# Fused value-output weights of a linear attention: 256-column matmuls with half copies, or one head at a time with whole copies

### What is the reference?

```
x = x + _L1_attn_ref(_layernorm(x), W_qkv, RF, W_out, b_out)
x = x + _L1_ffn_ref(_layernorm(x), ...)

# _L1_attn_ref, per head h:
phi_q, phi_k = relu(q @ RF), relu(k @ RF)
kv = jnp.einsum('bhnr,bhnd->bhrd', phi_k, v)
out = jnp.einsum('bhnr,bhrd->bhnd', phi_q, kv)
normalizer = jnp.einsum('bhnr,bhr->bhn', phi_q, phi_k.sum(axis=2))[..., None] + 1e-6
out = (out / normalizer).reshape(b, n, HEADS * DHEAD) @ W_out + b_out
```

### Which lines change?

Each head's part of `kvw` is its own matmul: its 64 columns of G as the stationary operand, 128 columns of `w_vo` moving, written to the rows of the output where the head belongs. Four pairs fill a bank, so that `kvw` takes two banks of the ring in place of four, and ScalarE copies each bank whole. `kvw_hi` and `kvw_lo` are made from `kvw` as before.

```diff
@@ RING
-        + [("kvw", n) for n in range(4)]
+        + [("kvw", n) for n in range(2)]
@@ READERS
-        ... "kvw": ((s_kva,), 8, 0, 0),
+        ... "kvw": ((s_kva,), 2, 0, 0),
@@ take_bank
-                        reads = 2 if kind0 == "kvw" else 1
-                        wait(pe, s, turn - lag, per, reads * (n0 - low_n + 1), per * NB)
+                        wait(pe, s, turn - lag, per, n0 - low_n + 1, per * NB)
@@ tensor, body
                     wait(pe, s_gtsb, b, 2, 2, 2 * NB)
-                    for n in range(4):
+                    for n in range(2):
                         bank = take_bank(pe, b, "kvw", n)
-                        for c in range(2):
-                            j = 2 * n + c
-                            last = pe.matmul(bank[:, 2 * D * c:2 * D * (c + 1)], gt_sb[:, j, :],
-                                             w_vo[:, 2 * j:2 * j + 2, :], start=True, stop=True)
+                        for c in range(4):
+                            j = 4 * n + c
+                            for i in range(2):
+                                rows = slice(HD1 * i, HD1 * (i + 1))
+                                last = pe.matmul(bank[rows, D * c:D * (c + 1)], gt_sb[:, j, rows],
+                                                 w_vo[:, 2 * j + i, :], start=True, stop=True)
                         last.then_inc(s_kv, 1)
@@ scalar, body
-                    for n in range(4):
-                        wait(act, s_kv, b, 4, n + 1, 4 * NB)
+                    for n in range(2):
+                        wait(act, s_kv, b, 2, n + 1, 2 * NB)
                         wait(act, s_kvl, b, 1, 0, NB)
-                        act.copy(kvw[0:HD1, 2 * n:2 * n + 2, :],
-                                 ps[0:HD1, ring_bank("kvw", n), :].rearrange("p (j i d) -> p j i d", j=2, i=2)
-                                 [:, :, 0, :]).then_inc(s_kva, 1)
-                        act.copy(kvw[HD1:P, 2 * n:2 * n + 2, :],
-                                 ps[HD1:P, ring_bank("kvw", n), :].rearrange("p (j i d) -> p j i d", j=2, i=2)
-                                 [:, :, 1, :]).then_inc(s_kva, 1)
+                        act.copy(kvw[:, 4 * n:4 * n + 4, :],
+                                 ps[:, ring_bank("kvw", n), :].rearrange("p (j d) -> p j d", j=4)).then_inc(s_kva, 1)
@@ scalar, before kvw_hi
-                    wait(act, s_kva, b, 8, 8, 8 * NB)
+                    wait(act, s_kva, b, 2, 2, 2 * NB)
```

More of the change, by code:

```diff
@@ L1267, in layer1 @@
         s_dn, s_xo, s_out = sem("c_dn"), sem("c_xo"), sem("c_out")
-        READERS = {"phi_k": ((s_k,), 8, 0, 0), "phi_q": ((s_q,), 8, 0, 0), "kvw": ((s_kva,), 8, 0, 0),
+        READERS = {"phi_k": ((s_k,), 8, 0, 0), "phi_q": ((s_q,), 8, 0, 0), "kvw": ((s_kva,), 2, 0, 0),
                    "inv": ((s_qn,), 8, 0, 0), "x3t": ((s_x3l,), 1, 0, -1), "x4t": ((s_x4l,), 1, 0, 1),
@@ L1563, in body @@
                         wait(act, s_gt, b, 2, i + 1, 2 * NB)
-                        wait(act, s_kv, b, 4, 0, 4 * NB)
+                        wait(act, s_kv, b, 2, 0, 2 * NB)
                         act.copy(gt_sb[:, 4 * i:4 * i + 4, :],
```

### Where does the old version spend its time?

The page is one execution under the profiler, slowest core; times in us unless marked ns, Lnnn a source line. Parts: engine busy times, 40 slices in busy tenths (PEclk is TensorE's granted clock), DMA queues, the critical chain, the costliest instruction groups (busy, mean ns, idle before and its releaser), DMA issues. The chain is left out here.

```text
span 2069.1 us, 42023 instructions
## 1 busy us (share of the span) xinstructions
PE 1924.0 (93%) x12407; PEld 1406.1 (68%) x12409; DVE 1444.7 (70%) x3427; ACT 1086.5 (53%) x2016; POOL 546.8 (26%) x597
## 2 busy tenths in 40 slices
PE   5999999999999999963999968999999999999996
PEld 3566656666666666542888856888888888778885
DVE  6778888787777778748965544666666666666655
ACT  1655666555566556542333325555555556555562
POOL 1222222222222222212620004333333333333311
PEclk9999999999999999986999988999999999999998
DMA  2340000000000000201532220000000000000000
GB/s 69 98 113 22 20 20 16 19 20 20 20 17 18 20 20 20 87 1 63 184 126 79 73 89 11 11 11 10 10 10 10 10 10 10 10 10 10 10 6 10
DMA packets 86465, 72.22 MB, mean 35 GB/s; under 512 B 10128, under 2 KB 72720, under 8 KB 86160
## 3 DMA queue, kind: packets, MB, share of 16 engines
q1 hardware_dynamic: 82320, 63.20, 10.8%
q0 software_dynamic: 4096, 8.40, 1.3%
HBM read 33.81 MB, written 20.97 MB: 26 GB/s over the span
## 5 line engine op out<-in xcount | busy, mean ns | idle before, releaser
L467 ACT ACTIVATE probs<-ps_b 128x512 f32<-128x512 f32 (+1 forms) x704 | 382.4, 560 | 327.7 <-PE ps_b L283 321.3
L525 DVE TENSOR_REDUCE neg_max<-ps_a 128x1 f32<-128x512 f32 (+3 forms) x704 | 422.0, 635 | 73.4 <-PE ps_a L274 73.2
L283 PE MATMUL ps_b<-q_pk,k_z 128*128 128x512 f32 (+3 forms) x1024 | 339.6, 383 | 2.0 <-ACT probs L467 1.9
L659 POOL TENSOR_SCALAR_AFFINE_SELECT probs<-probs 128x512 f32<-128x512 f32 x256 | 162.4, 635 | 641.8 <-ACT probs L467 641.8
L271 PE MATMUL ps_a<-k_z,q_pk 128*128 128x512 f32 (+1 forms) x704 | 291.3, 415 | 9.5 <-DMA k_z<-k_pk 6.1
L271 PEld LDWEIGHTS ps_a<-k_z,q_pk 128*128 128x128 f32 x704 | 134.5, 191 | 86.4 <-DVE neg_max L525 62.2
L299 PE MATMUL ps_o<-probs,v_pk 128*32 128x512 f32 (+3 forms) x2048 | 191.0, 445 | 0.0
L283 PEld LDWEIGHTS ps_b<-q_pk,k_z 128*128 128x128 f32 x1024 | 179.9, 196 | 8.7 <-ACT probs L467 7.1
L274 PE MATMUL ps_a<-mask_b,ident_b 128*128 128x128 bf16 (+2 forms) x704 | 179.4, 255 | 0.0
L274 PEld LDWEIGHTS ps_a<-mask_b,ident_b 128*128 128x128 bf16 x704 | 67.7, 96 | 126.0 <-issue 107.9
L1427 PE MATMUL ps<-xn,phi_k 128*128 128x130 f32 x1024 | 118.5, 276 | 0.0
(11 more groups left out here) (284 smaller groups left out, 4178.5 us busy)
## 6 DMA issues: line engine op xcount, KB each, us to landing
k_z<-k_pk SPq DMA_DIRECT2D x256, 64.0 KB, 2.0
x_sorted<-zeros SPq DMA_DIRECT2D x12, 512.0 KB, 4.8
x_in<-x_sorted SPq DMA_DIRECT2D x24, 256.0 KB, 2.8
y_sorted<-y_go SPq DMA_DIRECT2D x24, 256.0 KB, 2.3
w_gu<-in_w_gate SPq DMA_DIRECT2D x16, 256.0 KB, 2.8
w_gu<-in_w_up SPq DMA_DIRECT2D x16, 256.0 KB, 3.1
w_dn<-in_w_down SPq DMA_DIRECT2D x16, 256.0 KB
out<-x_res SPq DMA_DIRECT2D x16, 256.0 KB, 2.3
```

Source lines behind the costliest of these rows:

```text
L283: last = pe.matmul(ps_b[score_bank(B_BANKS, g, u)][:, h * n:(h + 1) * n], k_z[:, g, h0 + h, kb * P:(kb + 1) * P], q_pk[:, g, 0:n], start=( ...
L467: act.activation(probs[:, s % 2, h0:h0 + heads, 0:n], ps_b[score_bank(B_BANKS, g, u)][:, 0:heads * n].rearrange("p (h c) -> p h c", h=head ...
L525: dve.tensor_reduce(neg_max[:, ga % 2, s, h0:h0 + heads], ps_a[score_bank(A_BANKS, ga, u)][:, 0:heads * n].rearrange("p (h c) -> p h c", h ...
L659: pool.affine_select(out=diag, in_=diag, compare_op=ALU.is_ge, fill=0.0, base=0, pattern=[[0, GH], [-1, P]], channel_multiplier=1).then_in ...
```

### How long did it take before?

| what | value |
|---|---|
| time, median of 3 runs | 2074.74 us (2072.51 to 2076.98) |
| the profiled execution's own time | 2071.28 us |
| its span | 2069.1 us |
| TensorE, matmuls busy | 1924.0 us, 93% of the span |
| VectorE busy | 1444.7 us, 70% |
| ScalarE busy | 1086.5 us, 53% |
| GpSimd busy | 546.8 us, 26% |
| layer 1, from 1300 to 1900 us: TensorE busy | 594.63 of 600 us, at a granted clock of 1.00 |

### Did it help?

The kernel needs nearly the same time, 0.18% less.

| what | before | after |
|---|---|---|
| time, median of 22 runs each | 2075.02 us (2071.93 to 2077.21) | 2072.07 us (2069.36 to 2072.53) |
| ratio, 95% interval | | 0.9982 (0.9976 to 0.9989) |
| the profiled execution's own time | 2071.28 us | 2069.76 us |
| its span | 2069.1 us | 2067.6 us |

The kernel became faster by 0.18%, 2.95 us between the medians; the interval of the ratio stands for 2.3 to 5.0 us.

The account below looks back on a forecast made before the run. TensorE's work looks like the bound, but behind the changed matmuls a chain through the other engines ends last. `inv_half` 0.22 us earlier, times 16 turns, gives 3.5 us: from 2074.7 to 2071.2 us, range 2067.5 to 2075.0.

Parts of the forecast that it names:

- within 0.2%: Outcome for the whole kernel's time: a change of at most 0.2% either way, given chance 0.57.
- TensorE can keep almost nothing of what it saves: Behind the `kvw` stage: of 1.65 us saved a turn, almost nothing stays, as TensorE waits longer for the silu.
- the halves overlap in twos: `kvw` matmuls: 64-column halves in different output columns run overlapped, so the stage takes about 1.7 us, not 3.35.
- The way to slower: `kvw` matmuls: 64-column ones cost as much as full ones, 6.7 us; time about 2120 us; slower had chance 0.07.
- The term that was mis-sized: ScalarE's `inv_half` starts some 0.1 us after the reciprocal's end at 1617.99, not at 1618.31: 0.22 us a turn.
- nothing would change if the 64-column matmuls did not overlap at all: `kvw` stage stays near 3.35 us; last whole copy ends about where the last half copy did: no change.

### Why was the prediction right?

The measured gain is 0.18%, 2.95 us between the medians of 2075.02 and 2072.07 us; forecast were 3.5 us, a time of 2071.2 us, and "within 0.2%" as the likeliest outcome.

**Main cause.** The kernel got faster because ScalarE's last copy into `kvw` now ends before VectorE's reciprocal (of the attention's normalizer) does, and no longer 0.3 us after it. `inv_half`, the next instruction on ScalarE, needs both. It starts 4.25 us after TensorE's matmuls for `kvw` (the stage) begin, not 4.54, and with it the silus, VectorE's chain and TensorE's next matmuls. With TensorE's work untouched and only half of the copies made, one for each bank (half of the values in `kvw` are then wrong), the kernel before showed the same 4.25 us, turns, one for each batch, of 49.39 us (49.68 before, 49.38 after), and a time of 2068.48 us where before had 2073.13 on the same chip. With the changed matmuls and eight copies of 64 x 256 as before, the last copy ended 0.03 us after the reciprocal, and the turns took 49.40 us: any way of bringing the last copy forward by 0.3 us gives the gain.

**TensorE's own time.** The prediction said that TensorE can keep almost nothing of what it saves, as it comes earlier to its wait for a silu and waits longer there. So it was. The `kvw` stage shrank from 3.35 to 1.90 us, and the wait grew from 0.34 to 1.46 us. With three matmuls of a tile done twice ahead of that wait, the wait was 0.77 us and the turns stayed at 49.39 us; if TensorE set the pace of this stretch, that would have cost about 10 us, and the kernel took 2071.61 us where before had 2073.13. The share of 99% busy time in layer 1 hid this. In the kernel before, weight loads of this stretch already waited 0.34 and 0.30 us for silus, but the recorded ends of the matmuls in flight cover those waits. Outside this stretch TensorE hardly idles.

**The cap is the reciprocal.** It lasts 3.35 us for 128 x 512 elements and starts at the same place in both kernels. With a copy of 0.43 us in its place the changed kernel took 2041.66 us and the kernel before still 2074.87: without the reciprocal the change is worth about 2.0 us a turn (49.66 against 47.64). By the Trainium skill, "VectorE: DVE Perf Modes", section "First, the fixed hardware budget", the reciprocal is an iterative divide with a repeat count of 8. The trace agrees that it is dear: 3.35 us, 7.8 times the copy and 4.9 times the 0.69 us of the instruction that makes the normalizer from PSUM. The count of 8 itself no run here shows.

**Overlap of the 64-column tiles.** Forecast were 1.7 us for the stage if the halves overlap in twos, worked out from the 32-column matmuls; it takes 1.90 us, 1.76 times faster than 3.35. Of these, 1.73 us are the stream of the loads and 0.17 us a gap behind it that the forecast did not have. By the Trainium skill, "TensorEngine Tiling (Array Packing)", section "Theoretical Speedup", a dimension of at most 64 gives up to a factor of 2. The trace agrees, at 1.76. The way to slower that the prediction named, about 2120 us if 64-column matmuls cost as much as full ones, fell with this: one costs 62 ns of the stream, not 0.21 us.

**The term that was mis-sized.** The prediction let `inv_half` start "some 0.1 us" after the reciprocal's end, and so came to 0.22 us a turn and 3.5 us for 16; the handover takes 0.03 us, and the gain on this chain is 0.29 us, with 0.31 us in the mean of the 13 turns between the first and the last. Times 15 turns that is 4.4 to 4.7 us (over all 15 the two traces differ by 4.0), which lies in the interval of 2.3 to 5.0 us, as the 3.5 us do. That 3.5 stands so close to the measured 2.95 is partly luck: kernels whose turns agree within 0.03 us had medians from 1.5 to 4.65 us below the kernel before. Why the medians scatter is not shown; the traces, one execution each, show two places of that size. One is the way into layer 1: the first `inv_half` came at 1272.9 us where the granted clock was 0.86 from 1240 to 1270 us, and at 1277.5 where it was 0.76. The other is the first turn, which the prediction counted like the others. There TensorE has no experts to fill its time, and in most of the traces its granted clock fell behind the idle time: that turn took 47.60 us after the change (granted clock 0.66 from 1275 to 1290 us) and 47.32 before (0.77), so in these executions it brought no gain, and 45.92 with one copy for each bank (1.00).

**What was not tried.** The prediction also said that nothing would change if the 64-column matmuls did not overlap at all, since the last whole copy would then end where the last half copy did. Nothing here ran them one behind the other, and the rows speak rather against it. By an estimate from them, a stage of 3.35 us, a copy that starts 0.12 us (as in the changed kernel) to 0.41 us (as in the kernel before) behind it and 0.59 us for the copy give an end at 4.06 to 4.35 us. The reciprocal ends at 4.22 us and the last half copy ended at 4.52, so more than half of the gain would be there. Nor did any run put the silus ahead of `inv_half` on ScalarE. The silu for which TensorE waits does not use the reciprocal: the matmuls whose output it reads were over 2.0 us before it started, and it stands behind `inv_half` only by ScalarE's order.

### What carries over to other kernels?

An engine that is busy 99% of the time need not set the pace of every stretch. Lay the starts and ends of one turn side by side from a common zero, and see which engine's last instruction releases the next: what a faster engine saves can come out only up to where the next chain in parallel ends, here 0.3 us of 1.45. And where two parallel paths are of nearly equal length, only shortening both pays: neither the reciprocal alone (no gain) nor the matmuls and copies alone (3 us) gave what the two gave together (about 31 us of 2073, with a plain copy in place of the reciprocal).

### What did the runs show of the hardware?

- 32-bit float matmuls of 64 output columns, 128 moving columns each, put alternately in the lower and the upper half of the output rows, cost 62 ns of the stream each, where one lasts 276 ns; the 128-column ones with 256 moving columns cost 0.21 us.
- Behind the 64-column matmuls the first 128-column load waits 0.17 us with no releaser; behind the 128-column ones of before there was no such gap. By the Trainium skill, "TensorEngine Tiling (Array Packing)", section "Key Properties", a change of the tiling mode drains TensorE; the gap fits this, and so do the 0.84 us between the 32-column matmuls and this stage, in both kernels; that the drain is their cause is not shown.
- ScalarE starts an instruction that waits for VectorE 0.03 us after VectorE's end in the records (4.25 against 4.22 us).
- In the first turn of layer 1 TensorE idles for the reciprocal and `inv_half`, and in most of the traces its granted clock then falls for some us. From 1275 to 1290 us it was 0.66 behind 4.0 us of idle time (three kernels with the changed matmuls), 0.77 behind 2.52 us (two kernels), and 1.00 and 0.89 behind 2.23 us (one copy for each bank; the changed kernel with the short reciprocal).
- A copy of 64 x 256 from PSUM costs ScalarE 0.37 us and one of 128 x 256 just the same, one of 128 x 512 0.59 us: for the whole of `kvw` eight pieces take 3.10 us, two 1.17 us.
